# Twelve weight casts placed in the first FFN of a macaron block

**Profiler page.** How to read it: one execution, slowest core, us unless ns; L and a number is a source line. 1 busy time by engine, 2 the same in 40 slices (tenths; PEclk the granted TensorE clock), 3 DMA queues, 4 the chain that set the end, 5 groups by cost and what they waited for, 6 DMA issues and landing times.

```text
span 894.1 us, 25025 instructions; the slowest of 8 cores (877.5 to 894.1 us)
## 1 busy us (share of the span) xinstructions
PE 682.0 (76%) x9072; PEld 356.8 (40%) x9072; DVE 610.4 (68%) x977; ACT 384.5 (43%) x757; POOL 269.8 (30%) x329
## 2 busy tenths in 40 slices
PE   3877667958769778796697888967978788576786
PEld 3433332314325435352354343533544434145542
DVE  5566627895769577779694686796957855944352
ACT  2366645424325354462353443623545444233242
POOL 5566611123601121464001113650011333500131
PEclk9999989995569799999896898988969887696699
DMA  8479989641144262240736122305461211064001
GB/s 224 127 186 213 279 224 233 139 139 37 17 46 130 53 131 69 69 99 19 98 116 192 49 73 65 93 24 73 128 204 49 83 10 21 1 117 121 3 26 71
DMA packets 139287, 90.59 MB, mean 101 GB/s; under 512 B 109956, under 2 KB 114228, under 8 KB 138006
## 3 DMA queue, kind: packets, MB, share of 16 engines
q1 hardware_dynamic: 120480, 79.44, 32.8%
q0 software_dynamic: 1792, 9.03, 7.6%
q10 hardware_dynamic: 16896, 0.53, 1.1%
HBM read 74.33 MB, written 32.05 MB: 119 GB/s over the span
## 4 chain that ended last, share of the span: by engine, by line
PE 40%; DVE 25%; issue 16%; ACT 6%; POOL 5%; DMA 4%; ACTq 2%; DVEq 1%; SPq 0%; POOLq 0%
PE ps L482 10%; PE ps L692 7%; PE ps L426 5%; DVE cacc L853 4%; DVE cacc L850 4%; DVE xtmp L958 3%; POOL R L1356 3%; PE ps L571 2%; PE ps L564 2%; DVE xs L962 2%; DMA scr_r<-R 2%; POOL xln L1348 2%; ACTq L1666 1%; DVE lnst L790 1%; DMA scr_t<-xb 1%
## 5 line engine op out<-in xcount | busy, mean ns | idle before, releaser
L482 PE MATMUL ps<-x2s,wring 128*128 128x512 bf16 x768 | 201.1, 413 | 19.9 <-DVE kq L856 15.9
L482 PEld LDWEIGHTS ps<-x2s,wring 128*128 128x128 bf16 x768 | 73.5, 104 | 119.4 <-issue 55.2
L1484 POOL TENSOR_TENSOR Sm<-Sm,cols 128x512 f32<-128x512 f32 x32 | 33.8, 1057 | 224.3 <-DVE Sm L1034 156.7
L1356 POOL TENSOR_TENSOR R<-R,cfbias 128x1024 f32<-128x1024 f32 x32 | 68.2, 2131 | 85.7 <-ACT xln L1273 83.1
L1134 ACT ACTIVATE tails<-ps 128x3 f32<-128x3 f32 x96 | 16.5, 172 | 179.6 <-PE ps L482 138.4
L850 DVE SCALAR_TENSOR_TENSOR cacc<-ps,cconvw,cacc 128x510 f32<-128x510 f32 x96 | 71.2, 742 | 24.8 <-ACT tails L1134 18.9
L426 PE MATMUL ps<-wR,xTt 128*128 128x512 bf16 x256 | 72.1, 408 | 14.3 <-DVE R L822 5.8
L1416 POOL COPY cacc<-edges 128x3 f32<-128x3 f32 x96 | 22.8, 250 | 190.5 <-DVE kq L856 178.9
L853 DVE SCALAR_TENSOR_TENSOR cacc<-ps,cconvw,cacc 128x511 f32<-128x511 f32 x96 | 72.0, 750 | 10.0
L692 PE MATMUL ps<-wring,oT 128*128 128x512 bf16 x256 | 70.4, 425 | 8.2 <-DVE R L822 8.2
L822 DVE SCALAR_TENSOR_TENSOR R<-ps,R 128x512 f32<-128x512 f32 x64 | 43.9, 689 | 46.7 <-PE ps L426 46.7
(11 more groups left out here) (132 smaller groups left out, 1324.5 us busy)
## 6 DMA issues: line engine op xcount, KB each, us to landing
wring<-scr_w SPq DMA_DIRECT2D x120, 256.0 KB, 4.1
R<-x SPq DMA_DIRECT2D x16, 512.0 KB, 10.6
scr_r<-R SPq DMA_DIRECT2D x16, 512.0 KB, 11.5
R<-scr_r SPq DMA_DIRECT2D x16, 512.0 KB, 8.0
out<-R SPq DMA_DIRECT2D x16, 512.0 KB, 4.2
scr_x2t<-x2b SPq DMA_DIRECT2D x3, 1024.0 KB, 15.1
x2s<-scr_x2t SPq DMA_DIRECT2D x3, 1024.0 KB, 4.8
scr_w<-wk POOLq DMA_DIRECT2D x4, 512.0 KB, 8.9
```

What stands on the lines that cost most here:

```text
L482: mm = e.matmul(m.pp[tile_bank(sl, n)], slot[:, j * 128:(j + 1) * 128], m.x2s[:, j * 512:(j + 1) * 512], start=(j == 0), stop=(j == 7))
L1356: e.tensor_add(r[:], r[:], m.c_fbias[:]).then_inc(s.bias[k // 2], 1)
```

**Timings so far.**

| what | value |
|---|---|
| median of 3 executions | 891.98 us (891.0 to 892.33) |
| the profiled execution: its time, span of its slowest core | 895.7 us, 894.1 us |
| busy: TensorE, VectorE, ScalarE, GpSimd | 76%, 68%, 43%, 30% |
| software DMA queue: packets, MB, share of 16 engines | 1792, 9.03, 7.6% |
| median time from issue to landing: key casts (512 KB written), residual stores | 8.9 us, 11.5 us |
| 0 to 300 us: GpSimd L1338 waiting for ScalarE L1075 | 44.1 us in 18 waits |
| 0 to 300 us: VectorE L899 waiting for a residual store | 15.1 us in one wait |

**Computes.**

```python
def ffn(x):                       # W_real, W_imag unfolded from two small factors, 512x512
    xr, xi = split(x, 2, axis=-1)
    return concat([xr @ W_real.T - xi @ W_imag.T + bias_real,
                   xr @ W_imag.T + xi @ W_real.T + bias_imag], axis=-1)

def attn(x):
    q, k, v = (causal_dwconv(x @ W.T, cw, cb) for W, cw, cb in ...)   # kernel size 4
    g, beta = log_sigmoid(x @ Wg.T), sigmoid(x @ Wb.T)
    k = k / norm(k); q = q * Kd ** -0.5
    return gated_delta_rule(q, k, v, g, beta) @ Wo.T                  # 16 heads of 64

x = x + 0.5 * ffn(layernorm(x))
x = x + attn(layernorm(x))
x = x + 0.5 * ffn(layernorm(x))
```

**Modification.** All twelve casts of key, query and value weights are issued in the loop of the first FFN: one behind each of tiles 0 to 7, then one behind tiles 9, 11, 13 and 15. Before, eight stood there, behind the even tiles, and the four of the value weights stood in slab 0's projection stage. The order of the casts and those of the output weights stay.

```diff
@@ pool_front
         if i > 0:
             pool_nmr(e, m, s, 1, i - 1)
-        if i % 2 == 0:
-            pool_weight_cast(e, m, s, i // 2)
+        if i < 8:
+            pool_weight_cast(e, m, s, i)
+        elif i % 2 == 1:
+            pool_weight_cast(e, m, s, 8 + (i - 9) // 2)
     pool_nmr(e, m, s, 1, NTT - 1)
@@ pool_slab
     for n in range(24):
         pool_edge(e, m, s, sl, n)
-        if n in (3, 5, 7, 9):
-            pool_weight_cast(e, m, s, 8 + (n - 3) // 2)
```

**Outcome.** New time over old: 1.0122, so slower.

The changed kernel takes 901.77 us (median of 4 runs, 900.66 to 905.1) against 891.49 us before: ratio 1.0122, 95% interval 1.0091 to 1.0152. It is 10.3 us slower.

The account below looks back on a forecast made before the run. Pace was set by the first FFN's GpSimd and ScalarE loop, the last residual store's landing, then VectorE's convolutions. Only the landing counted: 892.0 + 1 = 893 us, range 887 to 898.

Parts of the forecast that it names:

- A cast hides in GpSimd's wait for ScalarE: First FFN loop: a cast holds GpSimd about 0.55 us within waits of about 2.5 us; four more cost nothing.
- Taking casts out of the projection stage gains nothing: Projection stage: the four casts issued from 141.4 to 157.6 us stood on no path, so no gain was expected.
- Four casts are 17 us of all transfer engines: Transfer engines: an estimated 4.2 us of all DMA engines per cast, 17 us for the four that move ahead.
- Most of it fits: Stretch 22 to 44 us, engines 0.42 busy: most of the 17 us fits; the rest queues toward the last store.
- The last store lands 1 us later, at most 5: Last residual store, ahead of the projection stage: landing 1 us later, range 5 earlier to 5 later.
- The slower way named: Saturated transfers push a full cast and part of another, about 5 us, ahead of last store: 897 us; slower 0.37.

**Why the prediction was wrong.**

The change made the kernel slower, 901.8 us against 891.5; 893 us had been predicted, within 887 to 898.

**The main cause.** The value casts behind tiles 13 and 15 share the transfer engines with the last residual stores, and the projection stage begins only when the last of these has landed. With these two casts put back into the projection stage, and nothing else changed, the kernel took 894.46 us (ratio 1.0044 to the kernel before on the same chip, against 1.0122), and the first convolution began at 141.3 us instead of 151.3. Small casts of 256 numbers in the four late places, with the value casts back in the projection stage, gave 893.39 us, ratio 1.0040: the bytes matter, not the issues.

**The lesser cause.** The key and query casts behind tiles 0 to 7, eight where there were four, slow the residual stores on whose landing SyncE's loads of x wait, and these loads themselves. VectorE stood 14.7 us for x, and the loop's last add came 7.0 us later. It takes the casts behind tiles 4 to 7 on top of those behind 0 to 3: with the four key casts behind tiles 0 to 3 and none behind 4 to 7 the kernel took 892.73 us, ratio 1.0016, and the loop ended on time. All eight without any late cast, the value casts in the projection stage, cost 0.28% (893.24 us): the last store then lands early, and the stage starts 3.2 us late at a floor, some 15 us behind the last add, which TensorE and ScalarE set. How much of the loop's delay is by slower stores and how much by slower loads no run separates.

**Step by step.**

- A cast hides in GpSimd's wait for ScalarE. Held: four small casts, behind tiles 1, 3, 5 and 7, added to the kernel before gave 891.55 us, ratio 0.9986.
- Taking casts out of the projection stage gains nothing. Held: from its first convolution to its last, slab 0's stage took 63.9 us before and after.
- Four casts are 17 us of all transfer engines. Held: the software queue's share of the first 140 us rose from 27.7% to 39.3%, 16.2 us, in the slowest cores, and by about 15 us in the medians of the cores. The Trainium skill, "DMA: Bandwidth & Descriptors", section "Issuing engines are not separate DMA queues", says that DMAs of every issuing engine end up on the same 16 engines and interleave; the traces agree, as GpSimd's casts lengthened SyncE's stores from a median of 11.5 us to 14.7.
- "Most of it fits" into the stretch at 22 to 44 us, where the transfer engines were 0.42 busy. **This step failed.** Only one of the four was issued there, three casts instead of two; the share rose to 0.63, 4.6 us of the 16. That room was real, as the run with four key casts behind tiles 0 to 3, which has the same three casts in this stretch, lost nothing. From 44 to 89 us, where the engines had been 0.79 and then 0.92 busy, there were five casts instead of three. There the loads of x for tiles 9 to 11 took 12.5 to 14.6 us instead of 6.0 to 10.8, and the loop ended 7.0 us later. The prediction had put nothing for that: it looked for room where the engines were idle, not where the casts would be issued.
- The last store lands 1 us later, at most 5. **This term was mis-sized.** VectorE's first step behind the store came at 149.6 us instead of 137.4, 12.2 us later: 7.4 us by its issue and 4.8 by its landing. The late issue alone is not the loss, as the runs with the same late issue and no full casts behind tiles 13 and 15 began their convolutions at 141.3 to 142.2 us: with these two casts VectorE's step came at 149.6 us, without them at 137.2, 12.4 us sooner. I had counted the casts behind tiles 13 and 15 as a shift of those behind 12 and 14. A run that kept the kernel before and added four casts behind tiles 9, 11, 13 and 15 took 907.72 us, with the first convolution 17.5 us later: the loop ended on time there, and the last tiles absorbed nothing.
- The slower way named, about 5 us of casts ahead of the last store and a time of 897 us, had the mechanism of the main cause. It put less than half of the 12.4 us that the two casts cost, and it did not have the late loop.

The 12.3 us at the stage's start became 10.3 us in the medians. In the profiled executions what follows slab 0's projections took 685.8 us before and 683.1 after (median of the cores); the six other kernels show 680.6 to 683.0, so I take this for a difference between executions, which no run here proves.

**What to carry to other kernels.**

Before moving transfers into a stretch where the engines show idle time, see when each of them will be issued: here one of the added casts fell into the idle stretch, and four casts behind the first four tiles cost nothing, while those behind the next four came where the engines were already busy and delayed the loop. Then ask which landing the stage waits for, and what is queued between; a loop that reuses buffers through "store, wait, load" passes a slow transfer on to its next tiles. Put background transfers where no wait for a landing ends a step, above all not in the last tiles ahead of a hand-over; here the projection stage, paced by VectorE, carried four casts for free.

**What was not expected of the hardware.**

Of four casts near the end the last two cost more than the first two. With none of them the last store landed 2.7 us after its issue, with value casts behind tiles 9 and 11 after 9.6 us, with those behind 13 and 15 as well after 21.7 us (medians of the cores): 6.9 us and then 12.1 us. The software queue's share of the first 140 us rose from 31.2% to 38.2% for the last two, 9.8 us for both. The cores of one run differ in this share by about 4 points, some 6 us, so that two casts delay a landing by more than their own transfer time is not shown.

SyncE itself can stand still in issuing: with four casts added to the late tiles of the kernel before, eight loads of 256 KB took 15.9 to 26.5 us to issue on the eight cores, 4.1 to 5.4 us without, and the store that the stage waits for was issued 16.5 us after the add that feeds it, instead of 0.8.
